# A two-layer block on one core: attention begun on half of the tokens, stages interleaved differently at their borders

### What does this kernel compute?

```python
mod = (_silu(L0_c) @ L0_wmod).reshape(4, 6, 1, -1)      # sa, ca, ga, sb, cb, gb
h = _layernorm(x) * (1 + ca) + sa
x = x + ga * _L0_attn_ref(h, A_log, B, C, D)            # diagonal state space as a long convolution
h = _layernorm(x) * (1 + cb) + sb
x = x + gb * _L0_ffn_ref(h, ...)                        # twice: local attention (8 heads, window 64), gated FFN
...
mod = (_silu(L1_c) @ L1_wmod).reshape(4, 6, 1, -1)
x = x + ga * _L1_attn_ref(_layernorm(x) * (1 + ca) + sa, W_Q, W_K, W_V)    # linear attention, 16 heads of 8
x = x + gb * _L1_ffn_ref(_layernorm(x) * (1 + cb) + sb, ...)               # expand to 512, butterflies, gelu, contract
```

### Which lines change?

The head loads the tables that it needs first on ScalarE's queue, and the other queue holds its weights until those have landed. Its last part works on one half of the tokens at a time. The attention's first copies wait for four blocks of `XA` instead of eight; the second half's norm and inputs are issued after the attention's step 0, and the copies into `X1` after its step 1. GpSimd forms `M2` instead of ScalarE, `M1` is written later, and several buffers lie elsewhere. At three borders the steps are issued in another order, and the first step of the linear attention is issued in three parts. The expansions of the butterfly FFN use two PSUM banks instead of four.

```diff
 def act_state_space(act):
-            for n, pre in enumerate(("L0", "L1")):
-                act.dma_start(cT[:, n, :], a[pre + "_c"].rearrange("b k -> k b")).then_inc(s.params, 16)
...
-            for t, name in ((srow, "srow"), (chan, "chan"), (powers, "powers"), (signs, "signs"), (anti, "anti"), (shift, "shift")):
+            for t, name in ((srow, "srow"), (chan, "chan")):
                 act.dma_start(t[:, :], a[name]).then_inc(s.consts, 16)
+            for n, pre in enumerate(("L0", "L1")):
+                act.dma_start(cT[:, n, :], a[pre + "_c"].rearrange("b k -> k b")).then_inc(s.wmods, 16)
+            for t, name in ((powers, "powers"), (signs, "signs"), (anti, "anti"), (shift, "shift")):
+                act.dma_start(t[:, :], a[name]).then_inc(s.forms, 16)
             act.preload_act_table_set("natural_log_exp_and_others")
-            act.wait_ge(s.params, N_PARAM)
-            act.activation(sil[:, 0, :], cT[:, :, :].rearrange("p l b -> p (l b)"), ACT.Exp, scale=-1.0).then_inc(s.negexp, 1)
+            act_deviation(act, 0, 0)
             act.wait_ge(s.ct_ps, 1)
             act.activation(C_row[0:S, :], PS[0:S, 0, 0:P], ACT.Copy).then_inc(s.ct_sb, 1)
-            act_deviation(act, 0, 0)
+            act.wait_ge(s.wmods, 16 * 4)
+            act.activation(sil[:, 0, :], cT[:, :, :].rearrange("p l b -> p (l b)"), ACT.Exp, scale=-1.0).then_inc(s.negexp, 1)
...
-            act_blocks(act, M2[:, :, :].rearrange("p g (c i) -> p g c i", c=CG), e2w[:, :, :], s.m2)
...
-            act_normalise(act, 1, 0, XP, H2)
-            act_deviation(act, 1, 1)
-            kept(6)
-            kept(7)
-            act_normalise(act, 1, 1, XP, H2)
-
-            for k in range(5, 8):
+            act_normalise(act, 1, 0, XP, H2)
+            act_second_inputs(act, (2, 3))
...
 def dve_state_space(dve):
...
+            dve_outputs(dve, 0, range(4))
+            dve_second_statistics(dve, 0)
+            dve_second_normalise(dve, 0)
+            dve_outputs(dve, 1, (0, 1))
+            dve_second_inputs(dve, (0, 1))
+            dve_outputs(dve, 1, (2, 3))
+            dve_second_statistics(dve, 1)
...
+        def pe_rest(pe, n):
+            if n == 0:
+                pe_second_turns(pe, 1)
+            if n == 1:
+                pe_keep(pe)
+
+        def act_rest(act, n):
+            if n == 0:
+                act_deviation(act, 1, 1)
+                act_normalise(act, 1, 1, XP, H2)
+                act_second_inputs(act, (6, 7))
+            if n == 1:
+                act_keep(act)
+
+        def dve_rest(dve, n):
+            if n == 0:
+                dve_second_normalise(dve, 1)
+                dve_second_inputs(dve, (4, 5))
...
+        def pe_second_turns(pe, h):
...
+        def act_second_inputs(act, ks):
...
+        def act_keep(act):
+
+            for k in range(8):
+                h, q = k // 4, k % 4
+                act.wait_ge(s.t1_ps, k + 1)
+                o = X1[:, 2 * h * N:2 * (h + 1) * N].rearrange("p (b k i) -> p b k i", b=2, i=CH)[:, :, :, 4 * q:4 * q + 4]
+                for b in range(2):
+                    t = act.activation(o[:, b, :, :], PS[:, 4 + q, :].rearrange("p (i b k) -> p b k i", i=4, b=2)[:, b, :, :], ACT.Copy)
+                t.then_inc(s.t1, 1)
...
 class Pipeline:
-            def step(self, n, parity=None):
-                for lag, f in self.stages:
+            def step(self, n, parity=None, part=None):
+                for lag, f, *named in self.stages:
+                    if part is not None and part not in named:
+                        continue
...
-        MEET = ("abababab", "ababab", "abababab", "ababab", "abbabab")
+        MEET = ("a b a b a b a b", "a b b a a b", "a b a b a b a b", "a b b:early a b:mid a b:late", "a b b b a b a b")
 
-        def in_turn(parts):
+        def in_turn(parts, rest):
 
             for n in range(-1, parts[0].first):
                 parts[0].step(n)
+                rest(parts[0].eng, n)
...
-                for which in order:
+                for which in (b.meets or order).split():
                     if which == "a":
                         a.step(drain)
                         drain += 1
                     elif lead < b.first:
-                        b.step(lead)
-                        lead += 1
+                        part = which[2:] or None
+                        b.step(lead, part=part)
+                        lead += part is None or part == "late"
...
 def pe_linear(pe):
-            return Pipeline(pe, GROUPS, ((0, down_weights), (0, lambda m, p: pe_turn_back(pe, Q0, m, p)), (0, qkv), ...
+            return Pipeline(pe, GROUPS, ((0, down_weights, "mid"), (0, lambda m, p: pe_turn_back(pe, Q0, m, p), "mid"), (0, qkv, "late"), ...
...
 # linear attention on ScalarE: scaled is "mid", all else "early"; on VectorE and GpSimd every stage is "early"
 def pe_butterfly(pe):
-                    within(pe, s.d_g, 0, m * 4 + (j - 3))
-                    pe.matmul(PS[:, 2 + j, :], wu[:, j * P:(j + 1) * P], HFG[:, par, :], start=True, stop=True).then_inc(s.d_up, 1)
+                    within(pe, s.d_g, 0, m * 4 + (j - 1))
+                    pe.matmul(PS[:, 4 + j % 2, :], wu[:, j * P:(j + 1) * P], HFG[:, par, :], start=True, stop=True).then_inc(s.d_up, 1)
...
-                                              (-1, lambda m, p: pe_turn(pe, Q1, m, p, taken))), 4, 1, 2)
+                                              (-1, lambda m, p: pe_turn(pe, Q1, m, p, taken))), 4, 1, 2, meets="a b b b b a a b")
...
 def _(sp):
+            sp.wait_ge(s.params, N_PARAM)
+            sp.wait_ge(s.consts, N_CONST)
             for n, pre in enumerate(("L0", "L1")):
                 sp.dma_start(wmod[:, n, :], a[pre + "_wmod"]).then_inc(s.wmods, 16)
+            sp.wait_ge(s.forms, N_FORMS)
             sp.dma_start(wu[:, :], a["L1_ffn_W_exp"]).then_inc(s.cweights, 16)
...
-                sp.wait_ge(*((s.m_res, GROUPS * (l - 1) + 1) if l else (s.t2, 8)))
+                sp.wait_ge(*((s.m_res, GROUPS * (l - 1) + 1) if l else (s.t2, 4)))
```

More of the change, by code:

```diff
@@ L107 @@
 d_up d_g d_dn d_y d_x4 d_ot d_o
-bu_t bu_y bd_t bd_y bias_w bb_t bb_y bb_sel bb_ps wc_ps wc wd_ps wd bcol
+bu_t bu_y bd_t bd_y bias_w bb_t bb_y bb_sel forms wc_ps wc wd_ps wd bcol
 held qk_nw
@@ L170, in area @@
             return v
-        XP, HP = area(0, 2, CH, D), area(TOK, 2, D, CH)
+        XP, HP = area(ARENA - TOK, 2, CH, D), area(TOK, 2, D, CH)
         HG, HS = area(2 * TOK, G, 2 * P), area(3 * TOK, G, B, NCH + 1)
-        YG, H2 = area(TOK, G, 2 * P), \
-            area(2 * TOK, 2, CH, D)
         at = 4 * TOK + G * B
-        UW, M1, M2 = area(at, G, P), area(at + G * P, G, P), area(at + 2 * G * P, G, P)
+        YG, H2 = area(TOK, G, 2 * P), area(at, 2, CH, D)
+        UW, M1, M2 = area(at, G, P), area(at + G * P, G, P), area(0, G, P)
         upre = area(3 * TOK, G, CG, CH)
         A_row, B_row, D_row, C_row = (area(3 * PADN + 1 + n * D, D, of=XB) for n in range(4))
-        maskf = area(at + 3 * G * P, TPB + 1, P)
+        maskf = area(G * P, TPB + 1, P)
         places, taken = [], 0
@@ L196, in build @@
         x_rows = a["L0_attn_x"].rearrange("b (k i) d -> (b k) (i d)", i=CH)
-        N_CONST, N_PARAM, N_ATT, N_FFN = 16 * 7, 16 * 6, 16 * 4, 16 * 12
+        N_CONST, N_PARAM, N_FORMS, N_ATT, N_FFN = 16 * 3, 16 * 4, 16 * 4, 16 * 4, 16 * 12
         def pe_state_space(pe):
@@ L211, in pe_state_space @@
             last.then_inc(s.psel_ps, 1)
-            pe.wait_ge(s.wmods, 16 * 2)
+            pe.wait_ge(s.wmods, 16 * 4)
             pe.wait_ge(s.sil, 1)
@@ L227, in pe_state_space @@
             pe.wait_ge(s.dg, 1)
-            pe.wait_ge(s.modrep_ps, 1)
+            pe.wait_ge(s.forms, N_FORMS)
             for j in range(CH):
@@ L231, in pe_state_space @@
             pe.matmul(PS[:, 4, 0:G * CH], ident[:, :], dg[:, :, :], start=False, stop=True).then_inc(s.m1_ps, 1)
[L232 to L235, removed]
+            pe.wait_ge(s.psel_m, 1)
             pe.wait_ge(s.pre, 1)
-            pe.wait_ge(s.wc, 1)
             for g in range(G):
-                if g == 12:
-                    pe.wait_ge(s.m1, 1)
-                t = pe.transpose(PS[:, (5, 6, 7, 4)[g // 4], (g % 4) * P:(g % 4 + 1) * P], upre[:, g, :, :], ident[:, :])
+                t = pe.transpose(PS[:, (5, 6, 7, 0)[g // 4], (g % 4) * P:(g % 4 + 1) * P], upre[:, g, :, :], ident[:, :])
                 if g % 4 == 3:
@@ L248, in pe_state_space @@
                     pe.wait_ge(s.uw, 4)
-                    pe.wait_ge(s.psel_m, 1)
                     pe.wait_ge(s.mods_ready, 2)
-                    pe.wait_ge(s.mods_ready, 1)
+                if k == 4:
+                    pe.wait_ge(s.m1, 1)
                 for g in (2 * k, 2 * k + 1):
@@ L280, in turned @@
                 t.then_inc(s.yt_ps, 1)
-            for k in range(4):
-                mixed(k)
             for q in range(4):
+                mixed(2 * q)
+                mixed(2 * q + 1)
                 turned(2 * q)
```

(125 more changed lines are left out.)

18 lines of the change are left out of this document (8 added, 10 removed).

### What does the profiler show before the change?

How to read it: one execution, slowest core, us unless ns; L and a number is a source line. 1 busy time by engine, 2 the same in 40 slices (tenths; PEclk the granted TensorE clock), 3 DMA queues, 4 the chain that set the end, 5 groups by cost and what they waited for, 6 DMA issues and landing times.

```text
span 1107.8 us, 22718 instructions
## 1 busy us (share of the span) xinstructions
PE 928.5 (84%) x7813; PEld 632.2 (57%) x7813; DVE 750.0 (68%) x1593; ACT 584.7 (53%) x1337; POOL 616.2 (56%) x363
## 2 busy tenths in 40 slices
PE   2885799999999879979999999997888565763887
PEld 2673377777777654435777777775543254552443
DVE  3685677777777645556777777775466399996442
ACT  2826477777777642236777777775322222121443
POOL 1110676667766645867666666664657078875210
PEclk9995799999999999989999999999899878886999
DMA  8001111111111102212112111211111000000011
GB/s 241 1 1 28 59 42 39 37 44 39 36 36 44 24 19 99 80 31 69 37 38 47 37 36 36 48 34 30 39 57 67 10 9 20 9 1 0 10 29 38
DMA packets 40469, 44.41 MB, mean 40 GB/s; under 512 B 12179, under 2 KB 27486, under 8 KB 40030
## 3 DMA queue, kind: packets, MB, share of 16 engines
q1 hardware_dynamic: 38140, 43.46, 14.4%
q10 hardware_dynamic: 2274, 0.26, 0.2%
HBM read 18.27 MB, written 2.10 MB: 18 GB/s over the span
## 4 chain that ended last, share of the span: by engine, by line
PE 64%; DVE 17%; issue 7%; POOL 5%; ACT 4%; DMA 1%; DVEq 1%; ACTq 1%; POOLq 0%; SPq 0%
PE PS L711 6%; PE PS L716 6%; PE PS L741 6%; PE PS L762 6%; PE PS L776 5%; PE PS L712 5%; PE PS L749 5%; PE PS L725 5%; PE PS L770 3%; PE PS L973 3%; PE PS L1362 3%; PE PS L1370 2%; PE PS L974 2%; POOL arena L1335 2%; DVE PS L1302 2%
## 5 line engine op out<-in xcount | busy, mean ns | idle before, releaser
L896 POOL TENSOR_TENSOR arena<-arena,ropes 128x1024 f32<-128x1024 f32 x64 | 214.2, 3347 | 202.7 <-DVE arena L866 196.1
L903 POOL TENSOR_TENSOR arena<-arena 128x1024 f32<-128x1024 f32 x64 | 151.2, 2362 | 7.3 <-issue 2.4
L823 ACT ACTIVATE arena<-PS,mxs 128x128 f32<-128x128 f32 x512 | 138.6, 391 | 0.3 <-DVE mxs L886 0.3
L848 DVE TENSOR_REDUCE floor<-arena 128x16 f32<-128x1024 f32 x64 | 78.1, 1220 | 87.7 <-ACT arena L804 87.7
L948 POOL TENSOR_TENSOR rsg<-mvg,mhalf 128x4 f32<-128x4 f32 x32 | 32.4, 1012 | 144.9 <-DVE mvg L944 144.1
L804 ACT ACTIVATE arena<-PS 128x1024 f32<-128x1024 f32 x64 | 65.7, 1026 | 82.9 <-PE PS L712 82.9
L1013 ACT ACTIVATE arena<-PS,b1c 128x512 f32<-128x512 f32 (+1 forms) x48 | 32.9, 686 | 110.7 <-PE PS L974 110.7
L886 DVE TENSOR_REDUCE mxs<-PS 128x8 f32<-128x1024 f32 x64 | 78.3, 1224 | 17.8 <-PE PS L741 14.0
L875 DVE TENSOR_TENSOR arena<-arena,ropes 128x1024 f32<-128x1024 f32 x64 | 82.6, 1290 | 11.4 <-DVE arena L866 10.7
L711 PE MATMUL PS<-wqkv,arena 128*128 128x512 f32 x128 | 74.8, 667 | 17.0 <-DVE arena L866 13.2
L776 PEld LDWEIGHTS PS<-arena,wo 128*128 128x128 f32 x512 | 68.6, 196 | 32.7 <-issue 29.0
(11 more groups left out here) (210 smaller groups left out, 1928.2 us busy)
## 6 DMA issues: line engine op xcount, KB each, us to landing
arena<-arena SPq DMA_DIRECT2D x128, 130.0 KB, 2.3
arena<-in_L_ffn_up_weights SPq DMA_DIRECT2D x9, 512.0 KB, 3.8
arena<-in_L_ffn_down_weights SPq DMA_DIRECT2D x9, 512.0 KB, 3.8
arena<-XA SPq DMA_DIRECT2D x128, 32.0 KB, 1.9
arena<-in_L_attn_x SPq DMA_DIRECT2D x2, 1024.0 KB, 6.6
arena<-XB SPq DMA_DIRECT2D x8, 256.0 KB, 2.2
out_x<-arena SPq DMA_DIRECT2D x8, 256.0 KB, 2.3
wqkv<-in_L_ffn_wqkv SPq DMA_DIRECT2D x2, 768.0 KB, 4.6
```

What stands on the lines that cost most here:

```text
L823: x = act.activation(EX[:, par % 2, k, :], PS[:, 4 + k // PAIRS, (k % PAIRS) * P:(k % PAIRS + 1) * P], ACT.Exp, bias=mxs[:, k:k + 1])
L896: pool.tensor_tensor(QS, QN[:, par % 2], tab, ALU.mult).then_inc(s.qk_s, 1)
L903: pool.tensor_tensor(QR.rearrange(halves, x=2), QC.rearrange(halves, x=2), QS.rearrange(halves, x=2)[:, :, ::-1, :], ALU.add).then_inc(s.q ...
```

### What were the times without the change?

| | before |
|---|---|
| median of 3 runs | 1110.36 us (1107.91 to 1110.46) |
| profiled execution, its own time | 1109.63 us |
| span in its profile | 1107.8 us |
| mean granted TensorE clock | 0.936 |
| busy: PE, DVE, POOL, ACT | 928.5, 750.0, 616.2, 584.7 us |
| chain that ended last | PE 64%, DVE 17%, issue 7%, POOL 5%, ACT 4% |

### What did the forecast say?

The prediction took TensorE to bound the long middle and a chain of waits between engines the head and seams. Gains of 12 (head) + 8 + 6 + 2 (seams) = 28 us gave 1083 us, range 1066 to 1101.

### Did it help?

Run time went up by 6.5%.

The changed kernel takes 1181.57 us, median of 4 runs (1180.07 to 1184.33), against 1109.8 us. The ratio is 1.0653, with a 95% interval of 1.0628 to 1.0677: it is 72 us slower. Its profiled execution took 1182.22 us.

The account below looks back on a forecast made before the run.

Parts of the forecast that it names:

- the view that the change leaves the kernel's long middle alone: Long middle: bound by TensorE, which the change leaves alone; the change acts only at the head and the seams.
- The prediction's own way to a slower kernel: ScalarE and VectorE stall in steps put ahead; attention's lead gives back all 18 us, every seam loses some 3: 1119 us.
- a gain of 2 us at the border from the first FFN to the second attention: First FFN to second attention: only 2 us gained, since ScalarE must change its table twice more.
- 5 + 12.8 - 6 = 12 us: Head: chain starts 5 us earlier, beginning on one half removes 12.8, 6 given back; 12 us gained.
- Its first two terms: Head: needed tables first start the chain 5 us earlier; beginning the attention on one half removes 12.8 us.
- The third term: First attention steps: other half's normalising, inputs and copies into X1 move between them, giving back 6 us.
- 8 us were forecast: Seam from FFN to linear attention: the divided step starts the layer norm earlier, gaining 8 us.
- 6 us of gain were forecast: Last seam: two expansions and a contraction go ahead, 10 us, less perhaps 4 of delay; 6 us gained.
- a delay of 4 us for GpSimd's last products: Last seam: the added step before VectorE's last maxima delays GpSimd's products by perhaps 4 us.

### Why was the prediction wrong?

It forecast 1083 us, 28 us less; the kernel became 72 us slower. The main cause is 62 table loads of ScalarE in the second attention: with the right table loaded once more, the changed kernel took 1122.28 us instead of 1181.57.

The prediction set out from the view that the change leaves the kernel's long middle alone, where TensorE sets the pace, and acts on the head and the borders only. No term of its sum stood for the middle, and that is where the loss lies: 59.5 us in the second attention and 11.0 in the first, of 72.6. TensorE was busy for 264 of 270 us in the second attention before (500 to 770 us) and for 273 of 330 after (510 to 840 us). The prediction's own way to a slower kernel, 1119 us, had the head's lead given back whole and 3 us lost at every border; the lead did go, but no loads and no pauses stood in it.

**Two table loads were counted, 62 were run.** The prediction counted a gain of 2 us at the border from the first FFN to the second attention, "since ScalarE must change its table twice more". This step failed. A load set by hand ahead of the attention's step 0 brings a table that has logarithm and exponential together. The change puts step 0 ahead of the last two FFN steps, one more than before; GELUs of these then replace the table (at 490.18 us, 0.5 us behind the first tile's logarithm), and nothing set by hand brings it back. From there the automatic loads change the table before the logarithm and again before the exponential of every remaining tile: 31 and 31 loads of 1.283 us, 79.5 us of ScalarE, of which 59.5 us reach the end. In the kernel before, the last GELU came ahead of the hand-set load (482.80 against 483.50 us), and no tile had a load. The shared table loaded once more, ahead of step 1, took the changed kernel from 1181.57 to 1122.28 us. The kernel before with nothing but this border's new order took 1166.04 us, in one run, against 1112.19, and its trace has the same loads.

The Trainium skill (ScalarE: Activation LUTs, Table sets: the hidden batching unit) lists one set that has both functions, so that one load serves both; and its page ScalarE activation tables: per-element evaluation and per-set limits (Table sets in the compiler and the runtime) says that the compiler places the loads block by block. The trace fits both: one load at 485.87 us served the first tile's logarithm and exponential, and a choice made for one stage was lost when another stage's steps came in between. The Trainium skill (ScalarE: Activation LUTs, What ACT_TABLE_LOAD costs) also gives about 1.38 us of draining beside the load of 1.283 us. Here the exponential begins 1.31 us after the logarithm ends (524.81 to 526.12 us), against 0.02 us without a load before (519.69 to 519.71 us), so the load is all that this change of table costs.

Even with its table in place that border gains nothing: from the first FFN's start to the second attention's sixth tile three traces with the new order and the right table took 134.5 to 136.0 us, three with the old order 132.9 to 134.2. In the kernel with the right table, VectorE's code moved back and the last border in its old order, the chain of waits there runs from the norm of the attention's first tile on VectorE (480.74 us) to the FFN's last gated products on the same engine (483.92 and 488.91 us): the FFN's last group stands behind that tile.

**A loop of VectorE moved by two instructions: +11 us, not foreseen.** In the first attention VectorE pauses 2.1 us once in each of the six rounds of its loop, after the second of the round's four steps; a round takes 35.9 us instead of 34.1. The trace records 394 of VectorE's instructions ahead of the loop's first, and 396 in the kernel before. That is all it takes: the kernel before with two instructions fewer there shows the same pauses and was 11.0 us later at the end of that attention (14.5 us in total), and the changed kernel with its table mended went from 1122.28 to 1113.44 us when two idle instructions moved the code back. No term of the sum stood for the place of code.

The Trainium skill (Runtime: NRT & Kernel Launch, Instruction fetch mechanics) says that an engine holds two pages of instructions, and that a taken branch to a target outside them waits for a fetch. The trace does not bear that out as the reason here. The pauses lie 17 us behind the branch (224.29 against 207.2 us), the first one (188.6 us) ahead of any branch, and from the branch to the next operation pass 1.0 us before and after alike. Nor is a fetch to be seen: the profile lists 29 and 26 packets on the two instruction queues before and after alike, and in the changed kernel none of them falls between 210 and 390 us, where five of the six pauses lie. That the place of the code decides is shown; how it does so stays open.

**The head: the gain came and was spent again.** The forecast was 5 + 12.8 - 6 = 12 us. Its first two terms, an earlier start of the chain and only half of the last part ahead of the attention, 17.8 us, came in at 13.2: the attention's first copy goes out at 87.89 us instead of 101.05. Of these, 3.1 us stand already at the last transposes (72.4 against 75.5 us; 5 were forecast) and 10.1 come behind them (12.8). The third term, 6 us given back to the first attention steps, was mis-sized: it measured 11.9. By the fourth tile's logarithm the lead was 1.3 us, and none at all in the kernel with the right table, VectorE's code moved back and the last border in its old order (134.95 against 135.00 us). The attention's lead is a chain through ScalarE and VectorE, tile after tile, and the second half's norm, its inputs and the copies into the kept stream went into that chain. The second tile's logarithm comes at 117.95 us, 21.1 us after the first one; before they were 8.6 us apart (110.06 and 118.66). VectorE's part even grew: two operations on 128x16 elements (at 100.49 and 103.05 us) took 2.31 and 2.20 us, beside 0.17 for their like. Both end within 0.1 us of two long operations of GpSimd; whether these held them up was not tested.

**The border to the linear attention: right in its mechanism.** 8 us were forecast, from a layer norm that runs under the last FFN steps. From the FFN's last gated product to the linear attention's first reciprocals pass 11.7 us in all five traces with the new order there and 22.4 to 23.8 in the three with the old one, so the border itself gave 10.8 us (22.5 to 11.7). That the stretch from the second FFN's start measured 8.8 in the changed kernel, so near to 8, is in part luck: the FFN ahead of the border took 2.0 us more there (96.9 against 94.9), and that stretch varies between 94.8 and 99.1 from trace to trace.

**The last border: the wrong sign.** 6 us of gain were forecast, 10 from the steps put ahead less a delay of 4 us for GpSimd's last products; it cost 10.3 us. The delay was the mis-sized part: it measured 15.5 us. ScalarE issues in order: with butterfly step 1 put ahead of the linear attention's last group, that group's exponentials stand behind four GELUs, the GELUs wait for TensorE's expansions, and those for VectorE's last maxima and the subtraction behind them (L1332), which themselves stand behind the norm of butterfly step 1. TensorE and ScalarE in time, after:

```profile
1077.51 5.56 PE L1419 MATMUL PS<-arena,wu 128*128 128x512 f32 x8 [6.79 <-DVE arena L1332]
1079.59 0.69 ACT L1449 ACTIVATE arena<-PS,bcol 128x512 f32<-128x512 f32 x1 [7.52 <-PE PS L1419]
...
1084.65 1.28 ACT L1311 ACT_TABLE_LOAD   x1
1085.95 1.06 ACT L1311 ACTIVATE arena<-arena 128x1024 f32<-128x1024 f32 x1
```

Before, these exponentials (of the last group) ran in the gap that the change fills:

```profile
1009.06 1.06 ACT L1252 ACTIVATE arena<-arena 128x1024 f32<-128x1024 f32 x1 [0.33 <-DVE arena L1273]
```

From 1009.06 to 1085.95 they came 76.9 us later, where the kernel was 61.4 us behind on entering the linear attention: 15.5 us lost, and GpSimd's last products, which end the chain there and wait for VectorE's work on them, came as much later. Since the kernel lost only 10.3 us, the steps put ahead gave back some 5, not 10. In the kernel with the table mended and VectorE's code moved back, the old order of this border took the time from 1113.44 to 1102.97 us. The two PSUM banks for the expansions are not the cause: they cost only 0.9 us over six groups, 53.9 us in each of the five traces that have them against 53.0 in each of the three with four banks.

What the change holds that is good: with both bad borders in their old order and VectorE's code moved back, 1099.59 us against 1112.19, a ratio of 0.9893 [0.9861, 0.9925], nearly all of it from the border to the linear attention: 1.6 us ahead of the kernel before at the second FFN's first statistics (769.09 against 770.66), 11.4 us at the linear attention's first reciprocals (876.60 against 888.04).

### What carries over to other kernels?

Before a step of one stage goes ahead of another stage's last steps, read ScalarE's functions in the new order: a table chosen by hand holds only until the next function that it lacks, and where a loop is entered with the wrong one, the price is paid at every tile. Put ahead only as much of a step as no engine that issues in order has to wait for: the border at which only a layer norm went ahead gained 10.8 us, the two at which whole steps went ahead lost. When a loop that the change did not touch shows one operation that is longer at the same place of every round, two idle instructions ahead of the loop are a cheap test.

### What did the runs show of the hardware?

- Two instructions more or fewer ahead of a loop of VectorE made a pause of 2.1 us in the middle of every round come or go, in both directions, in two kernels. Five of six pauses passed without a packet on the instruction queues.
- A load of ScalarE's table took 1.28 us, and 31 tiles with two changes each took 59.5 us longer: of the 2.57 us a tile, 1.9 us ended on the path.
